# A new order of TensorE's work in two attention layers, and the copies of transposed probabilities on VectorE

**Trace summary.** One profiled execution on the slowest core, in us unless ns is written; L12 is line 12 of the kernel. 1 busy time (PEld: TensorE's weight loads), 2 busy tenths in 40 slices (PEclk: granted clock), 3 DMA queues, 4 the chain that ended last, 5 costly groups with the idle time before them and its releaser, 6 DMA issues. The chain is left out here.

```text
span 1725.8 us, 24026 instructions
## 1 busy us (share of the span) xinstructions
PE 1395.5 (81%) x7276; PEld 891.5 (52%) x7276; DVE 1076.8 (62%) x1987; ACT 884.3 (51%) x2763; POOL 786.7 (46%) x886
## 2 busy tenths in 40 slices
PE   4689888889889689787888788888887478896996
PEld 2446556556556367564555555555554244442432
DVE  4566656656656367556576575665756367777785
ACT  4376766766766511225444444444444056665763
POOL 1387877877877444205343434434343000004565
PEclk9779999999999699997899899898998779996999
DMA  7100000000000200010000000000000324665871
GB/s 268 50 1 1 0 0 1 1 1 1 1 0 1 65 30 0 5 51 1 1 1 0 1 0 1 1 1 0 0 1 1 104 89 193 258 265 197 311 271 73
DMA packets 31064, 96.86 MB, mean 56 GB/s; under 512 B 3204, under 2 KB 4356, under 8 KB 26884
## 3 DMA queue, kind: packets, MB, share of 16 engines
q1 hardware_dynamic: 30256, 95.66, 14.8%
q10 hardware_dynamic: 724, 0.17, 0.0%
HBM read 58.07 MB, written 37.75 MB: 56 GB/s over the span
## 5 line engine op out<-in xcount | busy, mean ns | idle before, releaser
L497 ACT ACTIVATE soft<-ps,nmax 128x154 f32<-128x154 f32 x512 | 191.9, 388 | 243.1 <-DVE nmax L680 240.6
L387 POOL TENSOR_TENSOR soft<-soft,rec 128x512 f32<-128x512 f32 x256 | 266.7, 1042 | 0.0
L385 POOL TENSOR_TENSOR pn_rem<-soft,rec 128x104 f32<-128x104 f32 x256 | 100.7, 393 | 330.8 <-DVE rec L688 330.8
L497 ACT ACTIVATE soft<-soft,nmax 128x154 f32<-128x154 f32 x512 | 210.5, 414 | 67.8 <-DVE nmax L680 67.0
L392 POOL TENSOR_TENSOR soft<-soft,mask_add 128x616 f32<-128x616 f32 x128 | 178.0, 1391 | 110.6 <-DVE soft L669 110.1
L693 DVE COPY pT<-ps 128x512 f32<-128x512 f32 x128 | 88.1, 689 | 202.2 <-PE ps L985 201.4
L669 DVE TENSOR_SCALAR soft<-ps 128x616 f32<-128x616 f32 x128 | 101.8, 795 | 159.9 <-PE ps L985 159.2
L379 POOL TENSOR_TENSOR X<-X,bo_row 128x512 f32 (+1 forms) x96 | 122.1, 1286 | 103.7 <-DVE bo_row L615 90.1
L985 PE MATMUL ps<-ident,soft 128*128 128x128 f32 x1024 | 165.0, 287 | 0.0
L876 PE MATMUL ps<-k_hi,q_hi 64*128 64x308 f32 x512 | 111.1, 431 | 53.8 <-ACT soft L497 43.5
L985 PEld LDWEIGHTS ps<-ident,soft 128*128 128x128 f32 x1024 | 130.3, 150 | 9.0
(11 more groups left out here) (193 smaller groups left out, 3170.4 us busy)
## 6 DMA issues: line engine op xcount, KB each, us to landing
h_spill<-hx SPq DMA_DIRECT2D x56, 512.0 KB, 2.6
xq_t<-h_spill SPq DMA_DIRECT2D x16, 1024.0 KB, 5.7
raw<-h_spill SPq DMA_DIRECT2D x12, 1024.0 KB, 5.1
raw<-w SPq DMA_DIRECT2D x8, 1024.0 KB, 5.9
out<-X SPq DMA_DIRECT2D x8, 1024.0 KB, 4.6
X<-x_in SPq DMA_DIRECT2D x1, 5120.0 KB, 29.1
pT<-WkT SPq DMA_DIRECT2D x2, 1024.0 KB, 7.9
soft<-WvT SPq DMA_DIRECT2D x2, 1024.0 KB, 11.2
```

The lines of the kernel that those rows point to most:

```text
L385: pool.tensor_tensor(pn_rem[:, slot, :].rearrange("p (h k) -> p h k", h=HPG)[:, :, 0:REM], pr[:, slot, :, P:KEYS], r.broadcast_to([P, HPG, ...
L387: pool.tensor_tensor(pr[:, slot, :, 0:P], pr[:, slot, :, 0:P], r.broadcast_to([P, HPG, P]), ALU.mult).then_inc(pn_done, 1)
L497: i = act.activation(pr[:, k % PR_BUFS, h, :], src, ACT.Exp, bias=nmax[:, k % 2, h:h + 1], accum_out=rsum[:, k % PR_BUFS, h:h + 1])
```

**Timings so far.**

| | before |
|---|---|
| time, median of 3 runs | 1724.4 us (1717.49 to 1726.11) |
| time of the profiled execution | 1727.85 us |
| its span | 1725.8 us |
| PE busy | 1395.5 us (81%) |
| DVE busy | 1076.8 us (62%) |
| ACT busy | 884.3 us (51%) |
| POOL busy | 786.7 us (46%) |

**Reference program.**

```python
x = x + tanh(g_xattn[0]) * L0_xattn(layernorm(x), ctx, mask)       # clip, mask, softmax
x = x + tanh(g_ffn[0])   * (layernorm(x) @ W[idx] + b[idx])        # idx: argmax of logits + gumbel
x = x + tanh(g_xattn[1]) * L1_xattn(layernorm(x), ctx)             # softmax, no mask
x = x + tanh(g_ffn[1])   * L1_ffn(layernorm(x))                    # quantised, see below

def xattn(q, k, v):                    # both layers; the scale is 32 ** -0.5
    qh, kh, vh = heads(q @ Wq.T + bq), heads(k @ Wk.T + bk), heads(v @ Wv.T + bv)
    p = softmax(qh @ kh.T * scale)     # layer 0: clip(.., +-50000) + mask before it
    return (p @ vh) @ Wo.T + bo

def quant_linear(x, w, b):             # s_in = max(x) / 255, s_w = max|w| of a row / 127
    return clip(round(x / s_in), 0, 255) * s_in @ (clip(round(w / s_w), -128, 127) * s_w).T \
           + round(b / (s_in * s_w)) * s_in * s_w

L1_ffn = lambda x: quant_linear(relu(quant_linear(x, w1, b1)), w2, b2)   # 512 -> 2048 -> 512
```

**Patch.** Four things change together. PE computes the scores of unit k in unit k, so that the transposes come three units after the scores instead of four. The events stand at other units, and DVE takes them ahead of its other work in some units (`EVENTS_EARLY`). The copies of the transposes are all on DVE (`PT_ON_ACT` and `REST_ON_ACT` are empty), and the first copy of a group may have to wait for the `PV` event of the group before, as `pT` has room for one group. In the last block the bias is added in PSUM by one more matmul per output tile, and the addition to `X` moves from POOL to DVE. Statistics, normalisation and POOL's early additions stand at other units too.

```diff
-WINDOW = {1: [("Q", 2)], 2: [("Q", 3)], 3: [("PV", 3)], 4: [("WO", 0)], 5: [("WO", 1)], 6: [("WO", 2)],
-          7: [("WO", 3), ("PV", 0)], 8: [("XT", 0)], 9: [("XT", 1)], 10: [("XT", 2)], 11: [("XT", 3), ("PV", 1)],
-          13: [("Q", 0)], 14: [("Q", 1)], 15: [("PV", 2)]}
+WINDOWS = (
+    {0: [("Q", 2)], 2: [("Q", 3)], 3: [("PV", 3)], 5: [("WO", 0)], 6: [("WO", 1)], 7: [("WO", 2)],
+     8: [("PV", 0), ("WO", 3)], 9: [("XT", 0), ("XT", 1)], 10: [("XT", 2)], 11: [("XT", 3)], 12: [("PV", 1)],
+     13: [("Q", 0)], 14: [("Q", 1)], 15: [("PV", 2)]},
+    {1: [("Q", 2)], 2: [("Q", 3)], 3: [("PV", 3)], 5: [("WO", 0)], 6: [("WO", 1)], 7: [("WO", 2)],
+     8: [("PV", 0), ("WO", 3)], 9: [("XT", 0), ("XT", 1)], 10: [("XT", 2)], 11: [("XT", 3)], 12: [("PV", 1)],
+     13: [("Q", 0)], 14: [("Q", 1)], 15: [("PV", 2)]})
+STATS_AT = ((0, 1, 3, 5), (1, 1, 1, 2))
+NORMALISED_AT = ((6, 7, 8, 8), (4, 5, 5, 7))
+PRE_ADD_AT = ((8, 9, 10, 14), (8, 8, 11, 15))
+EVENTS_EARLY = ((5, 6, 7, 8), (5, 7, 8))
+PT_ON_ACT = ((), ())
+REST_ON_ACT = ((), ())
...
             def units(l, step, a, h, kind, a_static, b):          # ACT
...
-                    if l == 0 and (carried or k >= LAG_T) and k - LAG_T < UNITS:
-                        copy_pT(unit0, k - LAG_T)
+                    copy_pT(l, unit0, a, kind, k)
...
-            def copy_pT(unit0, k):                                 # DVE
+            def copy_pT(l, unit0, a, kind, k):
+                main, rest, after = copied_by(l, False, kind, k)
+                t = k - LAG_T
+                if after is not None:
+                    dve.wait_ge(a_full, a + after + 1)
+                if main or rest:
+                    dve.wait_ge(t_full, unit0 + (t + 1 + CREDIT))
+                if main:
+                    dve.tensor_copy(pT[:, 0:HPG, (t % SUB) * P:(t % SUB + 1) * P],
+                                    PTM.rearrange("p (h q) -> p h q", h=HPG)).then_inc(ptm_out, 1)
+                if rest:
                     dve.tensor_copy(pT[:, HPG, :], PTR).then_inc(ptr_out, 1)
...
                 for k in ks:                                       # PE
-                    if not draining and (k + 1 < UNITS or kind in ("first", "full")):
-                        pe.wait_ge(s_free, unit0 * 2 + ((2 * k if carried else max(2 * k, 0)) + CREDIT))
-                        if k + 1 == UNITS:
-
-                            pe.wait_ge(a_free, a + (Q0_USE if carried else Q0_USE_FIRST) + 1)
-                        scores((k + 1) % UNITS, now if k + 1 < UNITS else after)
+                    if not draining:
...
+                        pe.wait_ge(s_free, unit0 * 2 + ((2 * k - 2 if carried else max(2 * k - 2, 0)) + CREDIT))
+                        scores(k, now)
...
+            def add(step, k, s):                                   # DVE, last block; POOL's outputs() is gone
+                n = step * SUB + s
+                dve.wait_ge(o_scaled, k * SUB + (s + 1))
+                dve.tensor_tensor(tile_of(n), tile_of(n), row_tmp[:, s % 2, :], ALU.add).then_inc(o_done, 1)
...
+            def bias(bank):                                        # PE, last block
+                nc.tensor.matmul(ps[:, bank, :], ones_b[:, :], b2_rows[:, :], start=False, stop=True).then_inc(o_full, 1)
```

More of the change, by code:

```diff
@@ L88 @@
-assert carried_from("first") == carried_from("full") and carried_from("turn") == carried_from("last")
-Q0_USE = next(u for events in EVENTS["full"][0].values() for n, i, u, _ in events if (n, i) == ("Q", 0))
-Q0_USE_FIRST = next(u for events in EVENTS["first"][0].values() for n, i, u, _ in events if (n, i) == ("Q", 0))
+EVENTS = []
+for l, window in enumerate(WINDOWS):
+    drain = {k + UNITS: [(n, i) for n, i in es if n == "WO" or (n, i) == ("PV", 3)] for k, es in window.items()}
+    drain = {k: es for k, es in drain.items() if es}
+    EVENTS.append({"first": select(window, lambda n, i: of_before(l, n, i)),
+                   "full": select(window, lambda n, i: False),
+                   "turn": select(window, lambda n, i: n == "Q" and of_next(l, n, i)),
+                   "last": select(window, lambda n, i: of_next(l, n, i)),
+                   "end": select(drain, lambda n, i: False)})
@@ new lines, with use_of, former, former_use @@
+FORMER = {"first": None, "full": "full", "turn": "full", "last": "full"}
+LAST_WINDOW = ("turn", "last")
+def use_of(l, kind, name, i):
+    return next((u for es in EVENTS[l][kind][0].values() for n, j, u, _ in es if (n, j) == (name, i)), None)
+def former(l, kind):
+    return LAST_WINDOW[l] if kind == "end" else FORMER[kind]
+def former_use(l, kind, name, i):
+    return use_of(l, former(l, kind), name, i) - EVENTS[l][former(l, kind)][1]
+def carried_from(l, kind):
+    if former(l, kind) is None:
+        return []
+    events, uses, his = EVENTS[l][former(l, kind)]
+    return [(name, i, use - uses, hi - his) for name, i, use, hi in events.get(UNITS - 1, [])]
@@ L94 @@
+for l in range(LAYERS):
+    for name, i in [("PV", 2)] + [("Q", i) for i in range(NEXT_QUERIES[l])]:
+        assert use_of(l, "first", name, i) - EVENTS[l]["first"][1] == use_of(l, "full", name, i) - EVENTS[l]["full"][1]
+    first_tail = [(n, i, u - EVENTS[l]["first"][1]) for n, i, u, _ in EVENTS[l]["first"][0].get(UNITS - 1, [])]
+    assert first_tail == [(n, i, u) for n, i, u, _ in carried_from(l, "full")]
+ENDS = [max(EVENTS[l]["end"][0]) for l in range(LAYERS)]
 KV_USES, KV_HIS = CH + 2 * B, CH
@@ L246, in attention_layers @@
             part(("prologue", l), PROLOGUE, PROLOGUE)
-            part(("first", l), *EVENTS["first"][1:])
+            part(("first", l), *EVENTS[l]["first"][1:])
             part(("full", l), (STEPS - 2) * FULL_USES, (STEPS - 2) * FULL_HIS)
-            part((LAST_WINDOW[l], l), *EVENTS[LAST_WINDOW[l]][1:])
-            part(("end", l), *EVENTS["end"][1:])
+            part((LAST_WINDOW[l], l), *EVENTS[l][LAST_WINDOW[l]][1:])
+            part(("end", l), *EVENTS[l]["end"][1:])
             if l == 0:
@@ L293, in events_of, with copied_by @@
                 if k == ks[0] - 1:
-                    return CARRIED[kind]
+                    return carried_from(l, kind)
                 return events.get(k, [])
             return ks, draining, carried, events_of
+        def copied_by(l, mine, kind, k):
+            t = k - LAG_T
+            if t >= UNITS or (kind == "first" and t < 0):
+                return False, False, None
+            u = t % UNITS
+            main = (u in PT_ON_ACT[l]) == mine
+            rest = u % SUB == SUB - 1 and (u // SUB in REST_ON_ACT[l]) == mine
+            first = not any((v in PT_ON_ACT[l]) == mine for v in range(u - u % SUB, u))
+            g = u // SUB - 1
+            after = None
+            if (main or rest) and first:
+                if t < 0 or kind == "end":
+                    after = former_use(l, kind, "PV", g)
+                elif g >= 0:
+                    after = use_of(l, kind, "PV", g)
+                elif kind != "first":
+                    after = use_of(l, kind, "PV", 3)
+            return main, rest, after
         def load_biases(queue, l):
@@ L319, in after_values @@
             def after_values(l):
-                return at["end", l][0] + EVENTS["end"][0][max(DRAIN) - SUB][0][2] + 1
+                return at["end", l][0] + use_of(l, "end", "PV", 3) + 1
             xv = x.rearrange("(t p) n -> p t n", p=P)
@@ L341, in _ @@
             sp.wait_ge(pick, 10)
-            sp.wait_ge(a_free, at["turn", 0][0] + next(use for events in EVENTS["turn"][0].values()
-                                                          for name, i, use, _ in events if (name, i) == ("XT", 3)) + 1)
+            sp.wait_ge(a_free, at["turn", 0][0] + use_of(0, "turn", "XT", 3) + 1)
             idx = sp.value_load(gidx[0:1, 0:1], min_val=0, max_val=OPS - 1)
@@ L419, in units @@
                 for k in ks:
-                    if k == SUB and kind != "last":
+                    if k == STATS_AT[l][SUB - 1] + 1 and kind != "last":
                         rstd_of(step + (LN[l] + 1))
@@ L429, in units @@
                         final_rstd(step)
-                    if k in (8, 10, 12, 14) and kind in ("first", "full"):
-                        pre_add(step + (LN[l] + 1), (step + 1) * SUB, (k - 8) // 2)
+                    for s in range(SUB):
+                        if k == PRE_ADD_AT[l][s] and kind in ("first", "full"):
+                            pre_add(step + (LN[l] + 1), (step + 1) * SUB, s)
             layer_program(pool, 0, lambda l: None, prologue, units)
@@ L502, in exps @@
                         i.then_inc(exp_done, 1)
-            def copy_pT(unit0, k):
[L505 to L509, removed]
+            def copy_pT(l, unit0, a, kind, k):
+                main, rest, after = copied_by(l, True, kind, k)
+                t = k - LAG_T
+                if after is not None:
+                    act.wait_ge(a_full, a + after + 1)
+                if main or rest:
```

(130 more changed lines are left out.)

77 lines of the change are left out of this document (34 added, 43 removed).

**After the run.** The kernel now needs 0.7% less time.

The changed kernel takes 1711.08 us (median of 13 runs, 1706.73 to 1717.31), the one before 1724.4 us on the same chip; the ratio is 0.993, with a 95% interval of 0.9914 to 0.9946. It is faster, by 13 us. The span of its profile is 1709.2 us, against 1725.8 us.

A forecast was written before the change was run, and what follows sets the result against it. The prediction took PE to bound both attention layers, its idle time being what could be won. With 41 us won in layer 1, 0 in layer 0 and 5 in the last block, 1724 - 41 - 5 = 1678 us, range 1642 to 1722 us.

The forecast's parts named there:

- Layer 1, said: Layer 1: 28 us won in the 400 us stretch, that is 41 us over the layer's 590 us.
- PE's wait for ACT to free score banks: Layer 1: 23.6 us of PE's idle time in 400 us, expected to go with scores in their own unit.
- perhaps a third of PE's other waits: Layer 1: what the new table was to take of PE's waits other than that for ACT's score banks.
- 28 us in 400: Layer 1: total gain counted in the 400 us stretch, scaled to 41 us over a layer of 590 us.
- Layer 0, said: Layer 0: the better table and the fuller DVE were expected to cancel, for 0 us.
- a fuller DVE: Layer 0: copies add about 65 us to DVE, from 189 to 254 of 300 us, which "still fits".
- two copies in 16: Layer 0: first copies of two of four groups wait in DVE's queue for PV, clamps and maxima behind; no separate size.
- ACT's relief: Layer 0: taking the copies off ACT was said to be worth nothing, since ACT didn't bound.
- Last block, said: Last block: net 5 us won; 17.3 us of DVE's waits go, roundings shorten, against 22 us of additions and 32 matmuls.
- The longer bias chain on POOL: Last block: named as one of the costs set against the gains, without a size of its own.
- The other side: DVE bounds layer 0, units 4.0 to 4.5 us (+64 us), layer 1 wins 41: about 1742 us; slower, chance 0.10.
- the 46 us that were forecast: Whole kernel: the forecast gains, 41 us in layer 1 and 5 us in the last block.

**Why the prediction was right in its direction and wrong in its size.**

**The main cause.** The change gains in three places and gives most of it back in one. Moving layer 0's copies from ACT to DVE costs about 78 us, 74 of them in layer 0 itself: with those copies alone put back on ACT, the changed kernel took 1628.7 us instead of 1711.1 us (the profiles lie 77.9 us apart; the two medians were taken at different times, the kernel before taking 1719.4 us beside the first and 1724.4 us beside the second). Without that cost the change would have won 91 us of 1719 (ratio 0.946, 0.9416 to 0.9504).

**Layer 1, said: 41 us won, mostly because PE's wait for ACT to free score banks goes; measured: 54 us.** The mechanism was right. Before, PE computed a unit's scores a whole unit early, but DVE took their maxima only behind a copy that had to wait for the end of PE's unit. In the kernel before, DVE and PE around 1005 us:

```profile
1003.34 0.17 DVE L688 RECIPROCAL rec<-rsum 128x4 f32<-128x4 f32 x1
1007.96 0.69 DVE L693 COPY pT<-ps 128x512 f32<-128x512 f32 x1 [4.46 <-PE ps L985]
1008.57 0.54 DVE L639 TENSOR_SCALAR xn<-X,meanvar,rstd 128x512 f32<-128x512 f32 x1
1009.02 0.79 DVE L680 TENSOR_REDUCE nmax<-ps 128x4 f32<-128x616 f32 x1
```

```profile
1000.82 0.30 PE L876 MATMUL ps<-k_hi,q_lo 64*128 64x308 f32 x2
```

The scores were complete at 1001.1 us, their maxima began at 1009.02 us, and only then could ACT's exponentials free the banks. Two terms were mis-sized. The new table was to take perhaps a third of PE's other waits in layer 1; it took nothing: the old table with nothing but the scores moved gave 521.7 us, the whole change 521.4 us. The sum was loose too: 28 us in 400 is neither 23.6 us and a third of 17.3 us (29.4 us) nor 23.6 us and a third of all other idle time (38 us), and the layer lasted 576 us, not 590. And the clock was not counted: PE waited less, its granted clock rose from 0.91 to 0.96, and a matmul of that stretch took 171 ns of PE's busy time (342.29 us for 2006) instead of 184 (332.63 us for 1812), with 20 of them to a unit in both. In that stretch, PE's busy time per unit fell from 3.74 us (332.63 us for 89 maxima in 400 us) to 3.46 us (342.29 for 99), its idle time from 0.76 to 0.58 us: more of the gain is shorter busy time, which goes with the higher clock, than shorter waits. DVE still stands idle ahead of layer 1's copies for 106.0 of these 400 us; whether they cost something there, as in layer 0, was not tried.

**Layer 0, said: 0 us, a better table against a fuller DVE; measured: 51 us lost.** This is the step that failed. The table did win: with the copies on ACT and all else changed, layer 0 fell from 512.4 to 488.7 us, although the later scores by themselves, with the old table, cost it 10 us. But the copies on DVE cost 74 us there. The argument was one of load: 254 of 300 us of DVE "still fits". As to load, it was right: with a statistics instruction of the copies' length on DVE in place of each copy, and the copies on ACT, layer 0 took 487.2 us, with DVE busy for 261 of 300 us. (In the changed kernel itself DVE was busy for 222 of 300 us only, as fewer units fit into the stretch.) What doesn't fit is where a copy stands. It needs the transposes that PE does last in a unit, and DVE takes its instructions in order, so the maxima, clamps and low parts for which PE, ACT and POOL are waiting stand behind it. DVE waiting for those transposes and `PV` matmuls without copying anything cost 35 us; the copies themselves, put behind the waits, another 39 us. The prediction saw clamps and maxima stand behind two copies in 16, put no price on it, and left the other copies out. How the 39 us come about is argued and not shown alone: PE waited for the copies as long with them on DVE as on ACT (17.7 and 18.5 us between 80 and 560 us), while its waits for DVE's other results went from 25.8 us with the copies on ACT to 57.9 us.

That a queue is in order is what the Trainium skill says in "TensorE: Matmul & The Clock Gate", section "Architectural detail: the array is 16× 32×32, not 1× 128×128" ("ACT/DVE are strict FIFO"). The trace agrees: in layer 0 of the changed kernel, 78.1 of DVE's 79.8 us of waits in 300 us are ahead of the copies, and the maxima that follow wait 1.7 us. A low part of `ot`, whose high part ACT had ready at 321.55 us, started at 324.34 us, behind a copy that had waited 2.19 us for PE.

The stop at `PV`, which the prediction named for two copies in 16, was real but not the main part: with those two copies on ACT, layer 0 took 535.7 us, and 27 of the 74 us came back. With the copies on ACT these waits stand in ACT's queue, and layer 0 was the fastest of all (488.7 us); whether they cost something there too was not tried.

**ACT's relief, said: worth nothing.** No run has it alone. Whatever it was worth is in the 74 us that layer 0 lost when its copies left ACT, and the waits of PE for the copies (17.7 us from DVE, 18.5 us from ACT) show nearly no gain from it.

**Last block, said: 5 us won; measured: 13 us.** Direction and mechanism were right, the roundings were mis-sized: 17.3 us of DVE's waits less 22 us of additions leave them some 10 us in a net of 5, and whatever the 32 matmuls were to cost. With POOL's additions gone, a rounding fell on average from 807 to 519 ns and from 724 to 426 ns in the two halves, 35 us less over 128 of them (92.8 to 57.5 us), and DVE's 17.3 us of waiting for POOL went; the additions brought DVE 21 us, the bias matmuls PE 11 us of busy time. The product's scaling now waits 7.6 us for PE, so not all of DVE's relief counts. The longer bias chain on POOL was there too: DVE waited 3.1 us ahead of the second step's roundings, until POOL had the bias rows at 1589.0 us. No run has the last block's change alone, but the block took 352 us in every kernel that has it and 365 to 366 us in every one that has not.

**The other side.** The prediction's way to a slower kernel, DVE as the bound of layer 0 with units that "go from 4.0 to 4.5 us", came near the truth for their time (4.40 us), though DVE was 74% and not 85% busy. The kernel still ended faster, because layer 1 and the last block won 68 us rather than 46. The right direction was in part luck: with the 46 us that were forecast, the 51 us lost would have made it slower.

**What to carry to other kernels.**

A busy share says whether an engine has room for more work, not where in its queue that work may stand: an instruction that waits for the last thing another engine does in a round also delays everything queued behind it, and is worth trying on another engine (here ACT: 78 us) or last in its round (not tried here). When several parts change at once, read the stages from the trace one by one; here a difference of 17 us between the two profiles was 51 us lost and 68 us won. Before a producer is moved ahead, look where its consumer stands in its own queue: in layer 1 scores that came a unit early won nothing, and computing them a unit later won 54 us, while in layer 0 it cost 10 us.

**What the runs showed of the hardware that was not expected.**

A wait of PE can cost more than its own time, through the granted clock. In the kernel after, three stretches of one step of layer 0 (length, PE, PEld, DVE, ACT, POOL, granted clock, DMA):

```profile
304.00:321.00 17.00, 15.07 (x85) 10.59 (x84) 10.99 (x24) 5.35 (x25) 9.50 (x12) 1.00 0.00 1
326.00:333.00 7.00, 5.28 (x26) 4.31 (x24) 3.38 (x6) 3.53 (x11) 5.10 (x6) 0.50 0.00 1
334.50:338.00 3.50, 2.94 (x20) 1.47 (x22) 2.05 (x4) 2.22 (x9) 2.05 (x3) 1.00 0.00 0
```

From 304 to 321 us PE ran at the upper level (2.4 GHz); it then waited 3.14 us for DVE, ran at the lower one (1.2 GHz) from 326 to 333 us, and had the upper one again after that. This wait was paid once as a wait and again in the matmuls that followed: four transposes took 1.06 us at 327.11 us and 0.60 us at 320.77 us. Not every wait is paid twice: one of 1.93 us that ended at 317.78 us lies inside the first stretch, where the clock stayed at 1.00.

VectorE and GpSimd slowed one another in the last block. In the kernel before, a rounding of 512 elements took 0.43 us when POOL was idle and 1.49 us beside POOL's additions, one for each addition; the additions took 1.42 us each here, and 1.28 us in layer 1:

```profile
1600.84 0.43 DVE L1518 TENSOR_SCALAR hx<-scl 128x512 bf16<-128x512 f32 x1 [0.28 <-ACT scl L1355]
...
1694.20 1.49 DVE L1518 TENSOR_SCALAR hx<-scl 128x512 bf16<-128x512 f32 x1
```

```profile
1693.96 5.68 POOL L1282 TENSOR_TENSOR X<-X,b_r 128x512 f32<-128x512 f32 x4
```

The 807 ns of the kernel before are thus a mean of slowed and free roundings.

The Trainium skill's "SBUF — State Buffer", section "SBUF: two separate sides", describes a port pair that the two share as an exclusive lock, held for a whole instruction. The trace agrees as far as it goes: with the additions taken off POOL, the mean fell from 807 to 519 ns. What is left above 0.43 us stands in part beside POOL's bias chain, where six roundings took 6.77 us from 1579.26 us on.
